# A wider filler operation between adjoining scatters on GpSimd

### Which function is being tuned?

```python
x = x + tanh(g_xattn[0]) * L0_xattn(layernorm(x), ctx, ctx)      # decayed running sum
x = x + tanh(g_ffn[0])   * L0_ffn(layernorm(x), ...)             # base product + low-rank adapters
x = x + tanh(g_xattn[1]) * L1_xattn(layernorm(x), ctx, ctx, ...) # 16 heads, sigmoid probabilities
x = x + tanh(g_ffn[1])   * L1_ffn(layernorm(x), ...)             # 8 experts, top 2
# L1_ffn: tokens sorted by expert, then
#   h = gelu(xd @ w_in[e] + b_in[e]);  y = (h @ w_out[e] + b_out[e]) * p;  out.at[token].add(y)
```

### What does the change do?

The filler adds two operands of 192 columns instead of 2. Both operands are one column of `minus_half`, broadcast, and the output tile grows to 192 columns. The number and places of the fillers stay.

```diff
+PAUSE = 192
...
-        pause_t = sb("pause_t", [128, 2])
+        pause_t = sb("pause_t", [128, PAUSE])
...
-            paused = itertools.count(2)
+            paused, pause_in = itertools.count(2), minus_half[:, 0:1].broadcast_to([128, PAUSE])
 
             def pause():
                 pool.wait_ge(s_set_p, next(paused))
-                pool.tensor_tensor(pause_t[:, :], minus_half[:, 0:2], minus_half[:, 0:2], ALU.add).then_inc(s_set_p, 1)
+                pool.tensor_tensor(pause_t[:, :], pause_in, pause_in, ALU.add).then_inc(s_set_p, 1)
```

### What does the profiler show before the change?

How to read it: one execution, slowest core, us unless ns; L and a number is a source line. 1 busy time by engine, 2 the same in 40 slices (tenths; PEclk the granted TensorE clock), 3 DMA queues, 4 the chain that set the end, 5 groups by cost and what they waited for, 6 DMA issues and landing times.

```text
span 501.2 us, 13196 instructions
## 1 busy us (share of the span) xinstructions
PE 405.6 (81%) x4092; PEld 310.1 (62%) x4092; DVE 381.2 (76%) x1399; ACT 325.9 (65%) x667; POOL 278.9 (56%) x372
## 2 busy tenths in 40 slices
PE   2856899898989998989999788886699789979710
PEld 1524667676766766657677565675588678857500
DVE  3697688888899989988898783566586467569882
ACT  2555488786778887868789767765465546556600
POOL 3752322465556465655656435457766467757871
PEclk9999799999999999989999998998899999989975
DMA  7456345356546653995734855433445445869964
GB/s 249 142 169 189 118 137 168 107 170 169 167 126 185 181 148 107 232 254 169 214 105 130 228 172 164 126 114 117 128 138 175 144 139 157 251 213 331 325 224 173
DMA packets 74446, 87.13 MB, mean 174 GB/s; under 512 B 9437, under 2 KB 65226, under 8 KB 74250
## 3 DMA queue, kind: packets, MB, share of 16 engines
q1 hardware_dynamic: 66666, 67.39, 46.9%
q0 software_dynamic: 6816, 18.65, 10.3%
q10 hardware_dynamic: 896, 0.23, 0.2%
HBM read 51.07 MB, written 35.18 MB: 172 GB/s over the span
## 4 chain that ended last, share of the span: by engine, by line
PE 39%; DVE 18%; issue 13%; POOL 13%; DMA 7%; ACT 5%; another core or an unknown queue 2%; SPq 1%; POOLq 0%; ACTq 0%; DVEq 0%
PE ps_J L1642 11%; PE ps_F L1642 5%; POOL store_y L773 5%; PE ps_T L1651 4%; DMA store_x<-xn_E,slot_u 4%; PE ps_S L1743 4%; PE ps_O L1756 4%; PE ps_S L1642 2%; PE ps_G L1642 2%; PE ps_R L1818 2%; PE ps_O L1767 2%; DVE xs L2539 2%; DMA c_in<-in_ctx 2%; POOL result L767 2%
## 5 line engine op out<-in xcount | busy, mean ns | idle before, releaser
L773 POOL DMA_INDIRECT store_y<-y_out,y_row x78 | 80.6, 1033 | 45.4 <-DVE y_out L2916 33.8
L760 POOL DMA_INDIRECT store_x<-xn_E,slot_u x64 | 66.9, 1045 | 24.6 <-DVE slot_u L2617 14.0
L1124 ACT ACTIVATE prob<-ps_S 128x512 f32<-128x512 f32 x128 | 72.7, 594 | 7.8 <-PE ps_S L1743 6.5
L2904 DVE TENSOR_TENSOR h_lo<-h_f,h_hi 128x512 f16<-128x512 f32 x39 | 27.2, 698 | 29.2 <-ACT h_hi L1193 21.8
L1743 PE MATMUL ps_S<-q_stack,k_stack 128*128 128x256 f16 x256 | 46.0, 279 | 2.7 <-issue 1.4
L1756 PE MATMUL ps_O<-prob,v_wide 128*32 128x128 f32 x1024 | 42.3, 284 | 0.7 <-ACT prob L1124 0.7
L1642 PE MATMUL ps_F<-xb_hi,win_hi 128*128 128x256 f16 x112 | 31.2, 278 | 8.2 <-issue 5.4
L1185 ACT ACTIVATE h_f<-ps_F,bin_t 128x256 f32<-128x256 f32 x56 | 23.4, 470 | 21.1 <-PE ps_F L1642 9.3
L1642 PE MATMUL ps_J<-wout_hi,h_hi 128*128 x112 | 31.3, 280 | 4.6 <-DVE h_lo L2904 2.0
L733 POOL TENSOR_TENSOR rstd_E<-var_E,minus_half 128x2 f32<-128x2 f32 x16 | 11.4, 714 | 41.3 <-DVE var_E L2399 41.2
L1767 PE MATMUL ps_O<-wo_t,av 128*128 128x256 f32 x128 | 32.3, 396 | 1.0 <-issue 0.6
(11 more groups left out here) (283 smaller groups left out, 1447.1 us busy)
## 6 DMA issues: line engine op xcount, KB each, us to landing
xb<-store_x SPq DMA_DIRECT2D x39, 257.0 KB
parts_scratch<-parts SPq DMA_DIRECT2D x32, 256.0 KB, 2.2
k_stack<-parts_scratch SPq DMA_DIRECT2D x64, 128.0 KB
q_stack<-parts_scratch SPq DMA_DIRECT2D x128, 64.0 KB
y_got<-store_y SPq DMA_DIRECT2D x16, 512.0 KB
x_in<-in_x SPq DMA_DIRECT2D x16, 256.0 KB
c_in<-in_ctx SPq DMA_DIRECT2D x16, 256.0 KB
out<-result SPq DMA_DIRECT2D x16, 256.0 KB
```

The source lines that it names most:

```text
L760: pool.indirect_dma_start(store_x, bass.IndirectOffsetOnAxis(slot_u[q][:, at:at + 1], 0), xn_e[q][:, at, :], None).then_inc(s_scat[q], 16)
L773: pool.indirect_dma_start(store_y, bass.IndirectOffsetOnAxis(y_row[n][:, b:b + 1], 0), y_out[n][:, b, :], None).then_inc(s_y_kept[n], 16)
L1124: act.activation(prob[m % PROBS][:, 2 * n:2 * n + 2, :, :], bank_s[n], ACT.Sigmoid, scale=float(HD) ** -0.5).then_inc(s_prob[n], 1)
L2904: dve.tensor_tensor(h_lo[q][:, :, :], h_f32[q][:, :, :], h_hi[q][:, :, :], ALU.subtract) .then_inc(s_h_lo, 1)
```

### What were the times without the change?

| | |
|---|---|
| time, median of three (lowest to highest) | 501.27 us (499.5 to 501.69) |
| the profiled execution: time, span | 503.02 us, 501.2 us |
| busy: TensorE / VectorE / ScalarE / GpSimd | 405.6 / 381.2 / 325.9 / 278.9 us |
| granted TensorE clock, mean | 0.953 |
| chain of waits, whole span, by engine | PE 39%, DVE 18%, issue 13%, POOL 13%, DMA 7%, ACT 5% |
| ScalarE's `xn_E` (32 of them) idle before for scatters of `store_x` to land | 4.3 us in all |
| `pause_t` (67 of them), duration lowest / median / highest | 201 / 206 / 699 ns |

### Faster or slower?

Change in run time: -0.8%.

The changed kernel takes 497.22 us (median of 19 runs) against 501.27 us before (19 runs): ratio 0.992, 95% interval 0.9893 to 0.9947. The change makes the kernel 4 us faster. The profiled execution spans 497.8 us. Medians are over all executions; every ratio and its interval leave out those over 1.5% above the fastest of the same kernel, so a ratio differs a little from the quotient of the medians.

What follows compares the result with a forecast made beforehand. The prediction took TensorE and VectorE to bound the kernel where the fillers stand, with GpSimd mostly waiting. Of 26 us added, only 2 us in the front lengthen it: 501.3 + 2 = 503.3, said as 503 us, between 498.5 and 508.

Steps and rivals of the forecast that it cites:

- The change adds work only: Whole kernel: nothing is removed, so 501.3 us before plus 2 us gives 503.3 us.
- the other side: Later scatters reorder transfers and other engines' waits, giving back about 4 us, for 497 us; faster by over 0.5%: chance 0.2.
- An addition on 192 columns takes 601 ns, 0.39 us more.: Each GpSimd filler: 601 ns, from additions of 256 columns (734 ns) and 2 (207 ns); 26 us for all 67.
- The added time fills idle time of GpSimd.: 345 to 440 us: 31 fillers add 12 us, filling GpSimd's 31.3 us idle before its scatters, 24.5 of it for y_out.
- Five of the 28 front fillers lie on the path, 2 us.: Front: 28 fillers add 11 us; 5 taken as on the chain through pairs of scatters, 5 x 0.39 = 2 us.
- The placement of tiles: Follow-up's rival, not in the forecast: tiles behind the filler's move 760 bytes per partition; if that gains, 497 us (0.992).

### Why was the prediction wrong?

The forecast was 503 us, slightly slower. Measured were 497.22 us against 501.27.

**The main cause.** The 24 fillers between the two scatters of blocks 4 to 27 make the gain. With these alone widened the kernel took 496.70 us against 503.53 beside it (ratio 0.9895, interval 0.983 to 0.9961). From the result of block 9 to that of block 28 the four traces with narrow fillers there took 68.4 to 71.9 us, the four with long ones 62.6 to 65.4. In the first four TensorE was not busy for 8.3 to 10.0 us of it, in the others for 2.0 to 4.9, and the granted clock was about the same (0.98 to 1.00 and 0.97 to 1.00). What went away with the narrow fillers are waits of VectorE and ScalarE on products of TensorE that last past the recorded end of the product (late signals): from 360 to 445 us, 8.3 to 17.2 us in the first four, 0 to 5.6 in the others. That the fillers of this stretch make the gain is shown by experiment. That they make it through these waits is argued from the eight traces, and the sizes fit only roughly: from before to the changed kernel the waits fell by 2.7 us, the stretch by 4.4.

**"The change adds work only", the step that failed.** It was true of the operations, and the sum was made from them. But the time is also made of waits, and the prediction put their change at nothing: 27.0 us of waits on TensorE in the trace before (from 330 to 445 us) had no named releaser, and it left them out. They came and went with the spacing of the scatters: 5.6 us of them are left in the changed kernel. The mechanism named for the other side, later scatters that reorder transfers and waits to the kernel's gain, gave 497 us as its time, and this was right with too small a chance. Its size was a guess, so the match is in part luck, and its example, loads that get through between scatters, is not what the traces show: the waits that went are on TensorE's products.

**"An addition on 192 columns takes 601 ns, 0.39 us more."** It took 579 ns in the mean, 0.34 us more than the 237 ns of before, 22.9 us for all 67. This was nearly right. The filler takes 511 ns at the least and 1050 at the most, so a part of the mean is not its own work. VectorE's `h_lo`, an operation that reads two operands from SBUF, went from 698 to 753 ns in the mean, and VectorE's busy time from 381.2 to 389.2 us. The Trainium skill, "SBUF — State Buffer", section "SBUF: two separate sides", says that VectorE operations with two SBUF inputs and GpSimd operations that read SBUF exclude each other on a shared pair of ports; with that rule these rows agree, and no run here isolates it.

**"The added time fills idle time of GpSimd."** From 345 to 440 us it mostly did: GpSimd's idle time ahead of the scatters fell from 31.3 to 16.9 us. But 15 fillers (the middle) lie in a dense run of scatters from about 330 to 356 us, in which GpSimd waited before only once for more than 0.2 us, 1.74 us for a result of VectorE. The idle time averaged over a longer stretch hid it. There each filler delays the scatters behind it: from the first scatter of block 0 to the landing of block 3's last took 25.7 to 26.8 us with narrow fillers and 30.4 to 30.7 with wide additions. Block 8 needs the buffer that this landing frees, and in the changed kernel VectorE sat idle 6.49 us for it. So the late signals that vanished there, 14.8 to 21.5 us of waits, bought nothing that shows: from the result of block 0 to that of block 9 the traces with narrow fillers there took 42.6 to 48.6 us, those with wide additions 45.3 to 47.9. The kernel arrived earlier at a wait that ended later. With these 15 alone widened the kernel took 507.72 us against 503.53 (ratio 1.0113, 1.005 to 1.0177).

**"Five of the 28 front fillers lie on the path, 2 us."** Not shown. With the front fillers alone widened the median was 511.21 us against 509.33, without an interval. With all but the front ones widened the ratio was 0.9856 (0.9801 to 0.9912), against 0.992 for the whole change; the two were measured on different occasions, so what the front costs is left open. The lead of 2 us at about 140 us in the changed kernel's trace is not from the fillers, since a kernel with narrow ones there shows it too.

**The placement of tiles** was a rival that needed no filler at all. With the wide tile and the narrow operation the ratio was 0.9986 (0.9945 to 1.0028): none.

**What stays open.** Which part of the chip holds TensorE's results or their signals back while scatters follow closely isn't shown: the traces give the waits and their absence, no releaser. Nor is it shown how much of the gain between blocks 4 and 27 these waits make. And the parts do not add up: those 24 fillers alone at 0.9895 and the 15 of the middle alone at 1.0113 would give 1.0007, while both together measured 0.9856. The trace of the middle alone also lost time where its change has no filler: 37.8 us from the result of block 28 to that of block 38, against 33.3 to 35.1 in the other seven. So its 1.1% should not be read as the price of the middle fillers within the whole change.

### What carries over to other kernels?

When VectorE or ScalarE waits on TensorE for microseconds past the recorded end of the product, look at what GpSimd issues in those microseconds: here, with scatters spaced by a longer filler most of those waits were gone (27.0 us became 5.6), with no change on the engines that waited. Less waiting isn't yet less time: in the densest run 19.3 us of them went and nothing was gained there. Space them only where the issuing engine has idle time in that very stretch and enough output buffers lie between it and its producer. A stretch's mean idle time doesn't tell this; the timeline of the densest run does.

### What did the runs show of the hardware?

- By the records, VectorE and ScalarE waited for results of TensorE past the end of the product, VectorE up to 6.67 us (the copy of the last logits in the kernel with only the 24 fillers from 358 to 440 us widened), while indirect DMAs were issued mostly every 1.38 us. In the changed kernel the same run issued one every 1.7 to 2.2 us, and no such wait stood there.
- Two kinds of longer filler did the same here: a power on 2 columns (median 730 ns) and an addition on 192 columns (median 516 ns) both removed these waits from 330 to 360 us, and an addition on 2 columns (206 ns) left 14.8 to 21.5 us of them.
- A power on 2 columns took longer on GpSimd than an addition on 192: medians of 730 and 516 ns over 67 of each.
